# Decoder layer with expert routing: dense group 7 behind listed expert 4, one dense sum behind each listed expert, closing sums chunk by chunk

## The chip, the cores and the metric

The kernel is one program on one core of a Trainium2 chip. The metric is the time of one execution in microseconds of device time. Before the change three executions took 584.37 (the median), 582.62 and 3113.55 us.

## What is computed

One decoder layer for 32 sequences of 128 tokens with 128 features: self-attention, cross-attention with 16 heads over 77 context keys, and a mixture of 8 experts; a residual sum and a layer norm follow each. The change touches the last part only:

```
scores = softmax(xt @ Wr)                      # 4096 tokens, 8 experts
G, idx = top_k(scores.T, 1024)                 # each expert picks 1024 tokens
h   = gelu(X_in @ W1[e] + b1[e])               # 128 -> 512
X_e = h @ W2[e] + b2[e]                        # 512 -> 128
out[idx] += G * X_e                            # sums by token
x = layernorm(x + out)
```

## The kernel before, in words

Each engine has one list of instructions, written out by hand in the order in which it runs them; semaphores order the engines against each other. Nothing is planned by a tool. The last third of the time, from about 362 us of the profiled span, is the expert part.

**Two kinds of experts.** Experts 0 to 6 are *listed*: the tokens each picks are gathered from a table in device memory by indirect DMAs (`gather`, L821, eight of 128 rows), go through both layers, and are scattered into the expert's own tensor `spread[e]` (`scatter`, L834, eight indirect DMAs). Both run from GpSimd's queue. When all eight scatters have landed, SyncE loads `spread[e]` back in token order, in eight chunks of four sequences (`landed`, L691 to L697), and VectorE adds each chunk to the running total `fin` (`add_landed`, L1496). Expert 7 is *dense*: it is computed for all tokens and weighted with zero where a token was not picked. Its work comes in eight *groups* of four sequences: a hidden layer (`dense_hidden`, L1864 on, in the profile L1869; ScalarE applies the gelu), a result (`dense_result`, in the profile L1882), a copy by ScalarE (`dense_copy`, L1061) and a sum by VectorE into `fin` (`dense_add`, L1480, with its two lines L1489 and L1491).

**Where the groups stand.** Groups 0 to 4 (`IN_ROUTING` is 5) are computed during routing. Groups 5, 6 and 7 are placed by the table `TAIL` (L496), which TensorE, ScalarE and VectorE all read: the group's hidden layer stands behind the expert named, and its result between the two halves of the next expert's hidden layer. In the kernel before, group 7 is named with expert 6, the last: no expert follows, so its result stands alone behind expert 6, in PSUM bank 7.

**TensorE's list for a listed expert e**: hidden layer of the first 512 tokens (L1959), the result of a dense group if one is due, hidden layer of the other 512, second layer of the first half (L1981), transposes of the next expert's gathered rows (L1951), the index list of expert e + 3 (L1940), second layer of the second half, the hidden layer of a dense group if one is due. For expert 6 the second layers come out block by block, and VectorE finishes them one by one (`last_results`, L1451, in the profile L1458 and L1461), so that each of its eight scatters can start by itself.

**VectorE's list for a listed expert**: index preparation for expert e + 3, first result (L1470, L1474), additions of expert e - 2's landed chunks 0 to 3 (L1506), second result, chunks 4 to 7, dense sums. Groups 0 and 1 are summed behind expert 0, groups 2 to 4 behind expert 1, groups 5 and 6 behind experts 2 and 3. Behind expert 5 come expert 4's eight chunks, `last_results`, expert 5's eight chunks, and group 7's sum.

**The closing** (L2030 to L2040). For each of eight chunks TensorE adds `fin` ("kept sum", L2035) and the last expert's landed rows ("landed sum", L2039) in a PSUM bank by products with the identity. First all eight kept sums, then all eight landed sums. VectorE takes the statistics of a chunk (L1553 to L1558), GpSimd the power (L857), ScalarE normalizes chunks 0 to 6 (L1108), VectorE chunk 7 (L1564), and SyncE stores each chunk (L703).

Of the kernel before, what the change touches and what calls it, by code (L numbers as in the profile page):

```python
# [14 lines left out]
P = 128  # L15
B = 32
# [10 lines left out]
LISTED = E - 1  # L27
DENSE = E - 1
GROUPS_OF_FOUR = B // 4
BEFORE_GATES = 4  # L30
PER_ROUND = 3
IN_ROUTING = 5
# [79 lines left out]
SB = TOPK // P  # L112
# [88 lines left out]
def decoder_layer(nc, x, ctx_1024, ctx_rest, WqWkWo, Wv, bqkv, bo, W_Q, W_K, W_V, W_O, Wr, W1, b1, W2, b2, out):  # L201
    ctx = ExitStack()
    with ctx:
        def sb(name, shape, dt=F32):
            return ctx.enter_context(nc.sbuf_tensor(name, shape, dt))

        def sem(name):
            return ctx.enter_context(nc.semaphore(name))

        PS = ctx.enter_context(nc.psum_tensor("PS", [P, 8, 512], F32))  # L210
# [5 lines left out]
        ident = sb("ident", [P, P])  # L216
# [31 lines left out]
        fin = sb("fin", [P, B, P])  # L248
# [33 lines left out]
        landed = shared3[:, FC * TOPK:FC * TOPK + TOKENS].rearrange("p (b d) -> p b d", b=B)  # L282
# [161 lines left out]
        idx_done = sem("idx_done")  # L444
# [4 lines left out]
        hid_done = sem("hid_done")  # L449
        ye_full = sem("ye_full")  # L450
        ye_added = sem("ye_added")
        ye_done = sem("ye_done")
# [3 lines left out]
        landed_in = [sem(f"landed_in{c}") for c in range(B // 4)]  # L456
        landed_added = sem("landed_added")
        fin_full = sem("fin_full")
# [33 lines left out]
        def hidden_before(e):  # L492

            return FC * IN_ROUTING + 2 * FC * e + FC * sum(e > k for k in TAIL)

        TAIL = {1: IN_ROUTING, 2: IN_ROUTING + 1, LISTED - 1: IN_ROUTING + 2}  # L496
        CONSTS = 22

        def dense_piece(n):
# [5 lines left out]
                return "result", g, j  # L505
            return ("hidden", g + 1, j // 2) if j % 2 == 0 else ("result", g, j // 2)

        def dense_bank(g):

            return 7 if g == GROUPS_OF_FOUR - 1 else 1 + (g % 2 if g < IN_ROUTING else 1)  # L510

# [25 lines left out]

        ACT_UNITS = list(range(len(SETUP)))  # L540
        DVE_UNITS = [k for k, (kind, _) in enumerate(SETUP) if kind in "MN"]

        def values_pair(at):
# [163 lines left out]

        def sum_of(b):

            return PS[:, b // 4, b % 4 * P:(b % 4 + 1) * P]  # L710

        def blocks_through(e, n):


            return 2 * e + 1 + (n if e == LISTED - 1 else n // 4)
# [146 lines left out]
        def _(act):  # L862
# [188 lines left out]
            def copy_rows(e, h):  # L1051
                act.wait_ge(xeT_full, 2 * e + h + 1)
                act.activation(xeT[:, 512 * h:512 * h + 512], PS[:, 3 + h, :], ACT.Copy).then_inc(xeT_done, 1)  # L1053

            def gelu(k, h, c, bias):

                act.wait_ge(hid_full, k + 1)
                act.activation(hid[:, c, 512 * h:512 * h + 512], PS[:, HID_BANKS[k % len(HID_BANKS)], :], ACT.Gelu,  # L1058
                               bias=b1T[:, bias:bias + 1]).then_inc(hid_done, 1)

            def dense_copy(g):  # L1061

                act.wait_ge(dense_full, g + 1)
                act.activation(xall[:, 4 * g:4 * g + 4, :].rearrange("p b d -> p (b d)"), PS[:, dense_bank(g), :],
                               ACT.Copy).then_inc(dense_out, 1)
# [22 lines left out]
            for e in range(LISTED):  # L1088
# [3 lines left out]
                for n in range(2 * FC):  # L1092
                    h, c = divmod(n, FC)
                    if e in (0, LISTED - 1) and n == FC:
                        copy_rows(e, 1)
                    if n == FC and e - 1 in TAIL:
                        dense_copy(TAIL[e - 1])
                    gelu(hidden_before(e) + n, h, c, FC * e + c)
                if e in TAIL:
                    for c in range(FC):  # L1100
                        gelu(hidden_before(e) + 2 * FC + c, 1, c, FC * DENSE + c)
            dense_copy(GROUPS_OF_FOUR - 1)


            for c in range(B // 4 - 1):
# [7 lines left out]
        def _(dve):  # L1113
# [38 lines left out]
            def link(i):  # L1152
                links[0] += 1
                i.then_inc(chain, 1)
                dve.wait_ge(chain, links[0])
# [248 lines left out]
            g = gates[:, :, :].rearrange("p b e -> p e b")  # L1404
# [25 lines left out]
            def one_hots(e):  # L1430

                if e:
                    dve.wait_ge(list_full, e)
                link(dve.tensor_tensor(hot8[:, :, :], slothi[:, e, :].unsqueeze(2).to_broadcast([P, B, SB]),
                                       iota[:, 0:SB].unsqueeze(1).to_broadcast([P, B, SB]), ALU.is_equal))
                dve.tensor_tensor(tokens[:, :, :, 0], hot8[:, :, :],
                                  iotab[:, :].unsqueeze(2).to_broadcast([P, B, SB]), ALU.mult)
                dve.tensor_scalar(tokens[:, :, :, 1], hot8[:, :, :], pcol[:, 0:1], None, ALU.mult).then_inc(tokens_done, 1)
                for q in range(4):
                    b = B // 4 * q  # L1440
                    dve.tensor_tensor(onehot[:, b:b + B // 4, :], columns.unsqueeze(1).to_broadcast([P, B // 4, P]),  # L1441
                                      slotlo[:, e, b:b + B // 4].unsqueeze(2).to_broadcast([P, B // 4, P]),
                                      ALU.is_equal).then_inc(onehot_done, 1)
# [36 lines left out]
            def dense_add(g, landed_before):  # L1480

                if g == 0:
                    dve.wait_ge(fin_x, 16)
                    dve.wait_ge(b2b_in, 16)
                dve.wait_ge(dense_out, g + 1)
                if landed_before:
                    dve.wait_ge(landed_added, landed_before)
                four = xall[:, 4 * g:4 * g + 4, :]
                link(dve.tensor_tensor(four, four, b2b[:, DENSE:DENSE + 1, :].to_broadcast([P, 4, P]), ALU.add))  # L1489
                for b in range(4 * g, 4 * g + 4):  # L1490
                    i = dve.scalar_tensor_tensor(out=fin[:, b, :], in0=xall[:, b, :], scalar=weight[:, b:b + 1],  # L1491
                                                 in1=fin[:, b, :], op0=ALU.mult, op1=ALU.add)
                i.then_inc(dense_added, 1)
                added[0] += 1
# [25 lines left out]
            for e in range(LISTED - 1):  # L1520
                if e + 3 < LISTED:
                    one_hots(e + 3)
                results(e, 0)
                if e + 3 < LISTED:
                    make_idx(e + 3)
                if e >= 2:
                    add_landed(e - 2, 0, B // 8)
                results(e, 1)
                if e >= 2:
                    add_landed(e - 2, B // 8, B // 4)  # L1530
                if e < 2:
                    for k in range(IN_ROUTING // 2 * e, IN_ROUTING // 2 if e == 0 else IN_ROUTING):
                        dense_add(k, 0)
                if e - 1 in TAIL:
                    dense_add(TAIL[e - 1], B // 4 * (e - 1))
            add_landed(LISTED - 3, 0, B // 4)
            last_results()
            add_landed(LISTED - 2, 0, B // 4)
            dense_add(GROUPS_OF_FOUR - 1, B // 4 * (LISTED - 1))


            def fin_shift(c):
# [27 lines left out]
        def _(pe):  # L1570
# [304 lines left out]
            def dense_result(k, g, h, s, half):  # L1875

                if s == 0 and half == 0:
                    pe.wait_ge(hid_done, k)
                    if g >= 2:
                        pe.wait_ge(dense_out, g - 1)  # L1880
                for c in range(FC // 2 * half, FC // 2 * (half + 1)):
                    i = pe.matmul(PS[:, dense_bank(g), s * P:(s + 1) * P], hid[:, c, 512 * h + s * P:512 * h + (s + 1) * P],  # L1882
                                  w2d[:, c, :], start=(c == 0), stop=(c == FC - 1))
                if s == 3 and half:
                    i.then_inc(dense_full, 1)
# [24 lines left out]
            for r in range(ROUNDS):  # L1910
# [4 lines left out]
                          stop=True).then_inc(summed, 1)  # L1915
# [107 lines left out]
                        for half in range(2):  # L2023
                            dense_hidden(hidden_before(e) + 2 * FC + c, TAIL[e], 1, c, half)

            pe.wait_ge(idx_done, LISTED)
            for s in range(4):
                for half in range(2):
                    dense_result(hidden_before(LISTED), GROUPS_OF_FOUR - 1, 1, s, half)
            pe.wait_ge(ye_done, blocks_through(LISTED - 1, SB - 1))  # L2030
            for c in range(B // 4):
                pe.wait_ge(landed_added, B // 4 * (LISTED - 2) + c + 1)
                if c == B // 4 - 1:
                    pe.wait_ge(dense_added, GROUPS_OF_FOUR)
                pe.matmul(PS[:, c, :], ident[:, :], fin[:, 4 * c:4 * c + 4, :].rearrange("p b d -> p (b d)"),  # L2035
                          start=True, stop=False)
            for c in range(B // 4):
                pe.wait_ge(landed_in[c], 16 * LISTED)
                pe.matmul(PS[:, c, :], ident[:, :], landed[:, 4 * c:4 * c + 4, :].rearrange("p b d -> p (b d)"),  # L2039
                          start=False, stop=True).then_inc(fin_full, 1)  # L2040


def laid_out(inputs):
# [44 lines left out]
```

## Time and profile before

| | us |
|---|---|
| median of the runs shown | 584.37 |
| the profiled execution's own time | 583.43 |
| its span, first to last instruction | 581.6 |
| TensorE busy | 547.3 |
| VectorE busy | 411.6 |
| ScalarE busy | 335.6 |
| GpSimd busy | 259.3 |

The profiled execution took 1.8 us more than its span and 0.94 less than the median. Busy times add up to more than the span, since the engines run beside each other; an engine's share of busy time does not tell whether it sets the end. In the rows below a start is counted from the beginning of the span. In a timeline, the second number is the time from the first to the last instruction of the merged row, the square bracket tells how long the engine sat idle before it and what released it. An f32 matmul appears as two records. The names `shared`, `pn`, `pc` and `pT` are buffers used for several purposes: in the expert part `pT` holds the transposed rows, `pn` an expert's finished results, and `shared` gathered rows, hidden values or landed rows.

### The profile page before, as it was taken

The numbers are of one execution on the slowest core, as the hardware profiler recorded it, in microseconds if no ns is written. First come the engines' busy times: TensorE is split into PE (matmuls) and PEld (weight loads), VectorE is DVE, ScalarE is ACT, GpSimd is POOL, SyncE is SP. The second block draws the span as 40 slices with busy tenths as digits, with TensorE's granted clock in tenths as the row PEclk, the third lists the DMA queues.
The fourth block names the chain that finished last, engine by engine and source line by source line (L and its number), as shares of the span: only waits on it lengthen the run. The fifth ranks groups of instructions, "written<-read, shape, count | busy, mean of one in ns | idle before, by whom it ended". The sixth has DMA issues, their size and how long they took to land.

```text
span 581.6 us, 11403 instructions
## 1 busy us (share of the span) xinstructions
PE 547.3 (94%) x3556; PEld 438.6 (75%) x3556; DVE 411.6 (71%) x1024; ACT 335.6 (58%) x700; POOL 259.3 (45%) x369
## 2 busy tenths in 40 slices
PE   8999999999999999999999989988999999999980
PEld 7868887897888888789887768767578577667730
DVE  3686786787687688678777875679867674549663
ACT  3577776777767777776776553663432534343333
POOL 4123523435343353434435241003777777778632
PEclk9999999999999999999999998899999999999995
DMA  7033442332234023333303302910225262665552
GB/s 243 2 84 91 135 119 37 112 110 84 61 108 127 28 95 116 84 79 116 96 31 103 121 30 90 315 59 16 59 53 152 96 187 63 195 198 188 191 180 108
DMA packets 62150, 63.42 MB, mean 109 GB/s; under 512 B 11809, under 2 KB 48930, under 8 KB 61858
## 3 DMA queue, kind: packets, MB, share of 16 engines
q1 hardware_dynamic: 58096, 55.37, 30.9%
q0 software_dynamic: 3584, 7.58, 4.7%
q8 instruction: 20, 0.33, 0.2%
q14 instruction: 16, 0.13, 0.1%
q10 hardware_dynamic: 434, 0.02, 0.0%
HBM read 36.85 MB, written 26.08 MB: 108 GB/s over the span
## 4 chain that ended last, share of the span: by engine, by line
PE 80%; DVE 11%; ACT 4%; issue 2%; POOL 0%; POOLq 0%; DVEq 0%; ACTq 0%
PE PS L1624 17%; PE PS L1682 10%; PE PS L1654 9%; PE PS L1959 9%; PE PS L1981 9%; PE PS L1670 5%; PE PS L1869 4%; PE PS L1882 4%; DVE csum L1199 1%; DVE pc L1441 1%; ACT shared L914 1%; DVE cmax L1188 1%; PE PS L2035 1%; PE PS L1728 1%; PE PS L1722 1%
## 5 line engine op out<-in xcount | busy, mean ns | idle before, releaser
L790 POOL TENSOR_TENSOR pn<-pc,crcp 128x512 f32<-128x512 f32 (+1 forms) x93 | 80.4, 893 | 69.2 <-DVE crcp L1202 69.2
L1058 ACT ACTIVATE shared<-PS,b1T 128x512 f32<-128x512 f32 x88 | 60.3, 686 | 74.3 <-PE PS L1869 38.1
L830 POOL DMA_INDIRECT shared<-table,idx x56 | 55.9, 999 | 60.0 <-DVE idx L1448 43.6
L1654 PE MATMUL PS<-shared,x1T 128*128 128x512 f32 (+1 forms) x192 | 72.4, 513 | 1.2 <-ACT x1T L929 1.0
L840 POOL DMA_INDIRECT spread<-pn,idx x56 | 59.2, 1058 | 17.1 <-issue 16.1
L1654 PEld LDWEIGHTS PS<-shared,x1T 128*128 128x128 f32 x192 | 35.0, 189 | 37.6 <-issue 35.2
L885 ACT ACTIVATE shared<-PS 128x308 f32<-128x308 f32 x120 | 47.7, 429 | 25.6 <-PE PS L1624 25.2
L1188 DVE TENSOR_REDUCE cmax<-PS 128x16 f32<-128x1232 f32 x31 | 44.7, 1441 | 20.8 <-PE PS L1654 20.4
L1199 DVE TENSOR_REDUCE csum<-pc 128x16 f32<-128x1232 f32 x31 | 44.4, 1432 | 19.4 <-ACT pc L897 19.4
L1959 PE MATMUL PS<-pT,w 128*128 128x512 f32 x112 | 53.6, 611 | 3.3 <-ACT pT L1053 3.3
L1981 PEld LDWEIGHTS PS<-w,shared 128*128 128x128 f32 x448 | 51.7, 192 | 3.7 <-issue 3.1
L1981 PE MATMUL PS<-w,shared 128*128 128x128 f32 x448 | 52.9, 276 | 0.1
L885 ACT ACTIVATE pT<-PS 128x512 f32<-128x512 f32 (+2 forms) x97 | 44.1, 526 | 14.1 <-PE PS L1670 14.1
L809 POOL TENSOR_TENSOR rs<-ve,mhalf 128x2 f32<-128x2 f32 x16 | 11.3, 704 | 80.0 <-DVE ve L1258 80.0
L1193 DVE TENSOR_TENSOR pc<-PS,cmax 128x1232 f32<-128x1232 f32 x31 | 44.6, 1437 | 0.6
L1624 PE MATMUL PS<-cT_hi,heads_hi 128*128 128x308 f32 x128 | 43.9, 343 | 1.0 <-DVE r L1227 0.6
L897 ACT ACTIVATE pc<-pc 128x1232 f32<-128x1232 f32 x31 | 38.1, 1230 | 9.9 <-DVE pc L1193 9.5
L1959 PEld LDWEIGHTS PS<-pT,w 128*128 128x128 f32 x112 | 17.8, 189 | 31.9 <-ACT shared L1058 19.8
L1670 PE MATMUL PS<-ident,pn 128*128 128x128 f32 (+1 forms) x320 | 40.7, 274 | 0.9 <-ACT shared L914 0.5
L1682 PE MATMUL PS<-VOeven,pT 128*128 128x128 f32 (+1 forms) x320 | 38.5, 275 | 1.0 <-ACT pT L885 0.5
L1682 PE MATMUL PS<-shared,pT 128*128 128x128 f32 (+1 forms) x320 | 38.5, 275 | 0.5 <-ACT pT L885 0.5
L1624 PE MATMUL PS<-cT_hi,heads_lo 128*128 128x308 f32 x128 | 39.0, 305 | 0.0
(219 smaller groups left out, 1220.0 us busy)
## 6 DMA issues: line engine op xcount, KB each, us to landing
spread<-zeros SPq DMA_DIRECT2D x112, 128.0 KB, 1.9
shared<-spread SPq DMA_DIRECT2D x56, 256.0 KB, 4.3
xboth<-in_x SPq DMA_DIRECT2D x16, 256.0 KB, 2.6
w<-in_W SPq DMA_DIRECT2D x2, 1792.0 KB, 9.4
rest<-stage SPq DMA_DIRECT2D x56, 52.0 KB
table<-x SPq DMA_DIRECT2D x16, 128.0 KB, 1.9
fin<-table SPq DMA_DIRECT2D x1, 2048.0 KB, 17.9
out_x<-fin SPq DMA_DIRECT2D x8, 256.0 KB, 2.0
```

The source lines that it names most:

```text
L790: pool.tensor_tensor(pn[:, e, at_pn:at_pn + n * (b - a)].rearrange("p (h k) -> p h k", h=n), pc[:, e, :].rearrange("p (h k) -> p h k", h=H ...
L830: pool.indirect_dma_start(xg[:, e % 3, h, :], None, table, bass.IndirectOffsetOnAxis(ap=idx[:, e, h:h + 1], axis=0)).then_inc(gathered[e % ...
L840: pool.indirect_dma_start(spread[e], bass.IndirectOffsetOnAxis(ap=idx[:, e, h:h + 1], axis=0), ye[:, e % 2, h, :], None).then_inc(scattere ...
L885: act.activation(dst, src, ACT.Copy).then_inc(free[bank_of(at, name)], 1)
L1058: act.activation(hid[:, c, 512 * h:512 * h + 512], PS[:, HID_BANKS[k % len(HID_BANKS)], :], ACT.Gelu, bias=b1T[:, bias:bias + 1]).then_inc ...
L1188: dve.tensor_reduce(cmax[:, e, :], s, AX.X, ALU.max).then_inc(cmax_done, 1)
L1624: i = pe.matmul(bank, a, b, start=(n == 0), stop=(n == len(pairs) - 1))
L1654: i = pe.matmul(PS[:, n, 0:b - a], x1T[:, e, :], A[:, 2 * A_SLOT[phase] + e, a:b], start=True, stop=True)
L1670: i = pe.transpose(bank[0:rows, (c - a) * P:(c - a + 1) * P], pn[:, e, n:n + rows], ident[:, :])
L1682: i = pe.matmul(bank[:, 0:P], pT[0:rows, e, c * P:(c + 1) * P], VO[par][0:rows, e, c, :], start=(c == 0), stop=(c == CH - 1))
L1959: pe.matmul(PS[:, HID_BANKS[k % len(HID_BANKS)], :], w1[:, e, c * P:(c + 1) * P], xeT[:, 512 * h:512 * h + 512], start=True, stop=True).th ...
L1981: i = pe.matmul(y_bank(e, h, s), hid[:, c, (4 * h + s) * P:(4 * h + s + 1) * P], w2[:, e, c, :], start=(c == 0), stop=(c == FC - 1))
```

## The change

In the table `TAIL`, group 7 is named with expert 4 instead of expert 6. Its hidden layer then stands behind expert 4's second layer, its result between the two halves of expert 5's hidden layer, in bank 2 like groups 5 and 6, and its copy and its sum follow there; the lines that did this behind expert 6 are gone. Of groups 0 to 4, one is summed behind each of the experts 0 to 4; groups 5, 6 and 7 are summed behind experts 2, 3 and 5. In the closing, only chunk 0's kept sum comes ahead of the wait for expert 6's last results; from then on the order is landed sum 0, kept sum 1, landed sum 1, and so on. `SUM_BANKS` gives the same banks as before.

```diff
-        TAIL = {1: IN_ROUTING, 2: IN_ROUTING + 1, LISTED - 1: IN_ROUTING + 2}
+        TAIL = {1: IN_ROUTING, 2: IN_ROUTING + 1, 4: IN_ROUTING + 2}
...
+        KEPT_FIRST = 1
+        SUM_BANKS = (0, 1, 2, 3, 4, 5, 6, 7)
+
         def dense_bank(g):
-            return 7 if g == GROUPS_OF_FOUR - 1 else 1 + (g % 2 if g < IN_ROUTING else 1)
+            return 1 + (g % 2 if g < IN_ROUTING else 1)
...
-            dense_copy(GROUPS_OF_FOUR - 1)
...
-                if e < 2:
-                    for k in range(IN_ROUTING // 2 * e, IN_ROUTING // 2 if e == 0 else IN_ROUTING):
-                        dense_add(k, 0)
+                if e < IN_ROUTING:
+                    dense_add(e, B // 4 * max(e - 1, 0))
                 if e - 1 in TAIL:
                     dense_add(TAIL[e - 1], B // 4 * (e - 1))
             add_landed(LISTED - 3, 0, B // 4)
             last_results()
             add_landed(LISTED - 2, 0, B // 4)
-            dense_add(GROUPS_OF_FOUR - 1, B // 4 * (LISTED - 1))
...
-            pe.wait_ge(idx_done, LISTED)
-            for s in range(4):
-                for half in range(2):
-                    dense_result(hidden_before(LISTED), GROUPS_OF_FOUR - 1, 1, s, half)
-            pe.wait_ge(ye_done, blocks_through(LISTED - 1, SB - 1))
-            for c in range(B // 4):
+            def kept_sum(c):
                 pe.wait_ge(landed_added, B // 4 * (LISTED - 2) + c + 1)
                 if c == B // 4 - 1:
                     pe.wait_ge(dense_added, GROUPS_OF_FOUR)
-                pe.matmul(PS[:, c, :], ident[:, :], fin[:, 4 * c:4 * c + 4, :].rearrange("p b d -> p (b d)"),
+                pe.matmul(PS[:, SUM_BANKS[c], :], ident[:, :], fin[:, 4 * c:4 * c + 4, :].rearrange("p b d -> p (b d)"),
                           start=True, stop=False)
+
+            def landed_sum(c):
+                pe.wait_ge(landed_in[c], 16 * LISTED)
+                pe.matmul(PS[:, SUM_BANKS[c], :], ident[:, :], landed[:, 4 * c:4 * c + 4, :].rearrange("p b d -> p (b d)"),
+                          start=False, stop=True).then_inc(fin_full, 1)
+
+            pe.wait_ge(idx_done, LISTED)
+            for c in range(KEPT_FIRST):
+                kept_sum(c)
+            pe.wait_ge(hid_done, hidden_before(LISTED))
+            pe.wait_ge(ye_done, blocks_through(LISTED - 1, SB - 1))
             for c in range(B // 4):
-                pe.wait_ge(landed_in[c], 16 * LISTED)
-                pe.matmul(PS[:, c, :], ident[:, :], landed[:, 4 * c:4 * c + 4, :].rearrange("p b d -> p (b d)"),
-                          start=False, stop=True).then_inc(fin_full, 1)
+                if c >= KEPT_FIRST:
+                    kept_sum(c)
+                landed_sum(c)
```

## Rows read from the trace of the kernel before

**Rows 1.** The page: the span.

```profile
span 581.6 us, 11403 instructions
```

**Rows 2.** Chain of waits, 543 to 558: start, length, engine and what.

```profile
543.13 3.64 PE PS L1869 x16
...
551.40 6.87 PE PS L2035 x16
```

**Rows 3.** Timeline of GpSimd and SyncE: scatters, last reload.

```profile
527.19 1.00 POOL L840 DMA_INDIRECT spread<-pn,idx  x1 [0.30 <-issue]
...
531.21 1.50 POOL L840 DMA_INDIRECT spread<-pn,idx  x1 [0.30 <-issue]
...
539.56 0.97 POOL L840 DMA_INDIRECT spread<-pn,idx  x1 [0.30 <-DVE pn L1461]
...
549.24 1.26 POOL L840 DMA_INDIRECT spread<-pn,idx  x1 [0.30 <-issue]
...
551.82 3.65 SPq L697 DMA_DIRECT2D shared<-spread  x8
```

**Rows 4.** Line L697's issues between 552 and 556 us.

```profile
L697 SPq DMA_DIRECT2D shared<-spread x8: 328/430/432, 551.8 to 555.0; - x8
...
DMA to landing us min/median/max: 3.1/5.8/6.4
```

**Rows 5.** Timeline of the closing, all engines.

```profile
558.11 7.03 PE L2039 MATMUL PS<-shared,ident 128*128 128x512 f32 x16
...
559.24 0.89 DVE L1553 BATCH_NORM_STATS2 stf<-PS 128x6 f32<-128x128 f32 x4 [5.30 <-PE PS L2039]
...
562.25 10.40 ACT L1108 ACTIVATE fin<-PS,nmf,rsf 128x128 f32<-128x128 f32 x28 [10.22 <-DVE nmf L1545]
...
569.55 0.88 DVE L1553 BATCH_NORM_STATS2 stf<-PS 128x6 f32<-128x128 f32 x4
```

**Rows 6.** Timeline of TensorE: routing, experts 1 to 2, behind expert 4.

```profile
361.27 3.76 PE L1869 MATMUL PS<-xall,w1d 128*128 128x256 f32 x8
...
447.40 3.80 PE L1869 MATMUL PS<-xall,w1d 128*128 128x256 f32 x16
452.46 3.89 PE L1959 MATMUL PS<-pT,w 128*128 128x512 f32 x8 [1.26 <-ACT pT L1053]
456.19 3.73 PE L1882 MATMUL PS<-w2d,shared 128*128 128x128 f32 x32
459.76 3.79 PE L1959 MATMUL PS<-pT,w 128*128 128x512 f32 x8
...
512.69 7.66 PE L1959 MATMUL PS<-pT,w 128*128 128x512 f32 x16
```

**Rows 7.** Timeline of VectorE: a dense sum's start and end; experts 3, 5, 6.

```profile
434.31 0.69 DVE L1489 TENSOR_TENSOR xall<-xall,b2b 128x512 f32<-128x512 f32 x1
...
436.09 0.42 DVE L1434 TENSOR_TENSOR hot<-slothi,iota 128x256 bf16<-128x256 int32 x1
...
492.12 0.70 DVE L1470 TENSOR_TENSOR PS<-PS,b2b 128x512 f32<-128x512 f32 x1 [8.15 <-PE PS L1981]
...
524.76 0.69 DVE L1474 TENSOR_TENSOR pn<-PS,shared 128x512 f32<-128x512 f32 x1
...
529.38 6.10 DVE L1506 TENSOR_TENSOR fin<-fin,shared 128x512 f32<-128x512 f32 x10
535.81 1.33 DVE L1506 TENSOR_TENSOR fin<-fin,shared 128x512 f32<-128x512 f32 x2 [0.33 <-DMA shared<-spread]
...
537.38 0.35 DVE L1461 TENSOR_SCALAR pn<-PS,shared 128x128 f32<-128x128 f32 x1
```

**Rows 8.** Stretches: length, five engines' busy time, granted clock, DMA.

```profile
360.00:360.50 0.50, 0.50 (x5) 0.50 (x5) 0.41 (x2) 0.03 (x1) 0.00 (x0) 0.75 0.37 78
...
367.00:368.00 1.00, 1.00 (x7) 0.69 (x6) 0.39 (x6) 0.69 (x1) 0.00 (x0) 0.96 0.90 387
...
568.50:569.00 0.50, 0.00 (x0) 0.00 (x0) 0.47 (x4) 0.50 (x3) 0.50 (x1) 0.50 0.00 0
```

More of the change, by code:

```diff
@@ L708, in sum_of @@
         def sum_of(b):
-            return PS[:, b // 4, b % 4 * P:(b % 4 + 1) * P]
+            return PS[:, SUM_BANKS[b // 4], b % 4 * P:(b % 4 + 1) * P]
         def blocks_through(e, n):
```

## The prediction

> **What bounds the kernel now.** I read the page first, then the chain of waits for its last hundred microseconds, then the timelines of TensorE, VectorE, GpSimd and SyncE over the expert stage, and last the granted clock. The page gives a span of 581.6 us [rows 1]; what sets its end is in the chain. It runs over TensorE nearly without a break: expert 6's work, dense group 7's hidden layer (543.13) and result, sixteen kept-sum passes, two for each f32 sum (551.40 to 558.27), then the first landed sum [rows 2]. Only then does it pass to VectorE's statistics. So up to there every microsecond of TensorE work delays the end. The last reload of rows has its first issue at 551.82 us, and its first chunk takes 3.1 us to land: 554.9. It then waits 3.2 us for TensorE to get through the kept sums, so that its sum starts at about 558.2 [rows 2, 3, 4, 5]. That wait is what could be won.
>
> **What moves.** Group 7's 16 + 32 matmul records, 8 kept sums and 8 landed sums are TensorE's work in both kernels. What changes is what lies beside it. Before, group 7 and the kept sums (543 to 558 us) lie beside the last scatter and the reload (539.56 to 554.9), which need nothing of TensorE once expert 6's last y block is out. After, group 7 stands before expert 5's and 6's results, and so before that scatter.
>
> **Step 1, group 7 in the middle: +8.63 us for all of expert 5's and 6's results.** Groups 5 and 6 show the price. The hidden layer behind expert 1 starts at 447.40 and expert 2's first hidden matmul at 452.46: 5.06 us, of which 1.26 is TensorE waiting for ScalarE, whose copies of the gathered rows queue behind four gelus. The result between expert 2's halves takes 456.19 to 459.76: 3.57 us [rows 6]. Where no group stands there (behind expert 4 now), TensorE starts the next hidden matmuls with no idle at 512.69 [rows 6], so nothing absorbs this. Bounds: 7.2 us if the ScalarE wait were covered, 8.63 as seen.
>
> **Step 2, the sums on VectorE: little.** One dense sum costs 434.31 to 436.09, 1.78 us [rows 7]. Groups 1 to 4 are spread from behind experts 0 and 1 to one behind each of experts 1 to 4. Behind experts 2 and 3 there are then two of them, 3.6 us, where VectorE sits idle 8.15 us before expert 3's first result [rows 7]; I cost this at nothing, and without that idle it would be those 3.6 us late. Group 7's sum is the one that counts: behind expert 5's second result VectorE makes twelve chunk additions (the last four of expert 3, all eight of expert 4), and the dense sum is put between the four and the eight, ahead of `last_results`. VectorE is late there already: the additions start at 529.38, wait 0.33 us for a landing and end at 537.14, and only then is expert 6's first y block taken up, done at 537.38 + 0.35 = 537.73 [rows 7]. Adding 1.78 and taking off the 0.33, which the delay covers, block 0 is done at 537.73 + 8.63 + 1.45 = 547.8. Bounds: 0 if landings are later than VectorE, 1.78 whole. TensorE's second half of expert 6 waits for block 0 too; I cost that at nothing, since the scatters behind it are paced by GpSimd.
>
> **Step 3, GpSimd, scatters: +8.35 us.** Before, GpSimd's queue has a backlog: expert 5's scatter starts at 527.19, 1.74 after its first result at 525.45, expert 6's at 539.56, 1.83 after block 0 [rows 3, 7]. After, it has slack: expert 5's scatter can start at 525.45 + 8.63 = 534.1, and eight at 1.3 to 1.8 us end by about 545.7, before 547.8. So expert 6's scatter starts at 547.9, 8.35 later than before, and with the same 10.94 us from the first start (539.56) to the last end (550.50) it ends at 558.85. The 1.8 is the spacing beside VectorE's additions (1.50 us for one, 0.97 otherwise) [rows 3]. Bounds: 8.35 - 1.75 = 6.6 if GpSimd's backlog hides its share and the ScalarE wait is mild, 9.9 if three more of the eight are stretched by 0.52. The Trainium skill, SBUF — State Buffer, "A bandwidth-pool intuition that's wrong", gives about 3100 ns for a DMA of GpSimd's queue that overlaps a VectorE copy, against 620 alone; by that figure three more stretched ones would cost an estimated 7.4 us. The trace shows 1.50 against 0.97 [rows 3], and I go by it.
>
> **Step 4, reload and first sum: +5.0 us.** First issue 551.82 + 8.35 = 560.2, landed 563.3, one sum 6.87/8 = 0.86 us and a start 0.1 later: VectorE's statistics start at 564.24 instead of 559.24 [rows 2 to 5].
>
> **Step 5, chunk by chunk: +1.7 us.** Only chunk 0's kept sum is done ahead. For each of the other seven TensorE does kept and landed sum, 1.72 us, between landings; before it did 0.86, and VectorE set the pace with (569.55 - 559.24)/7 = 1.473 us a chunk [rows 5]. TensorE becomes the bound by 7 x 0.245 = 1.7. The eight landings end some 10 us after the first issue: the last issue at 555.0 and 6.4 us at most [rows 4], one every 0.9 us from 554.9, faster than either. ScalarE's four per chunk fit as well: 28 in 10.40 us, 1.49 a chunk [rows 5].
>
> **Step 6, the clock: +2.9 us.** After chunk 0's kept sum, near 554, TensorE has nothing to do until 563.3. The trace shows what idling does: the last matmul ends at 558.11 + 7.03 = 565.14, and by 568.5, 3.4 us later, the granted clock is 0.50 (1.2 GHz) where it was 1.00 (2.4 GHz) [rows 5, 8]. So the closing sums begin at 1.2 GHz. The one low stretch inside the kernel lasts from 360.25 (half of a stretch with mean 0.75) to 367.1 (a stretch with mean 0.96), 6.8 us, and the last 5.8 of it under dense f32 matmuls, begun at 361.27 [rows 6, 8]. At half speed for 5.8 us, 2.9 us are lost, all on TensorE's path now. Bounds: 0 (no fall), 3.4 (the whole 6.8), and as an extreme 15 x 0.86 = 12.9 if it never rises. The Trainium skill, TensorE: Matmul & The Clock Gate, under "HAM oscillation", warns that a matmul loop that waits for DMA is throttled anew and starts each time cold; it speaks against this change, and the trace agrees by its 0.50 after the last matmul.
>
> **Sum.** 5.0 + 1.7 + 2.9 = 9.6. Chunk 7's statistics start at 564.24 + 12.03 + 2.9 = 579.2 instead of 569.55; what follows (the last aggregation, power, scaling, the store and the program's end) stays. The profiled execution took 583.43 us: 583.43 + 9.6 = **593.0 us**. It is 0.94 below the median shown, 584.37; I leave that in the range. The forecast's own range: low 583.43 + 3.25 + 1.7 = 588.4, high 583.43 + 6.55 + 1.7 + 3.4 = 595.1.
>
> **Rivals.**
> - **Clock stays up** (chance 0.15): as above without step 6, 590.1 us. For it: the gaps of 1.26 us among the experts cost no clock, and the idle time may come out shorter. Against: some 9 us of idle, where 3.4 were enough.
> - **Clock stays low through the closing** (0.08): 583.43 + 6.7 + 12.9 = 603.0 us. For it: waits on landings between sums. Against: sums follow each other without a gap once two chunks have landed, and that kind of work raised it at 367.1.
> - **VectorE and GpSimd late** (0.10): the denser additions behind expert 5 stretch scatters and the last blocks, 2 to 4 us more, 595 to 597. For it: 1.50 against 0.97 [rows 3]; against: only the last additions overlap expert 6's scatter.
> - **Not slower** (0.07): GpSimd's queue, not TensorE, sets the experts' end, and the added TensorE time vanishes in its backlog. The reload still starts at 551.82, chunk 0 is summed at 555.8 instead of 559.1, and the end is 583.43 - 3.3 + 1.7 = 581.8 us. It decides only if the backlog exceeds 8.6 us; the rows show 1.74 and 1.83 [rows 3, 7]. That the group does not move at all is no case: TensorE, ScalarE and VectorE all read the table in which expert 4 takes the last expert's place.
>
> The forecast gets the remaining 0.60. Two per cent, about what a measurement of this kernel can tell from no change, is 11.7 us, that is 595.1. Above it: rival three of the list mostly (0.07), rival two (0.08) and the forecast's upper end with the 0.94 added (0.12): slower 0.27. Faster: no case reaches 571.8, and I leave 0.02 for what no row shows. Within 2%: 0.71. The range reaches from 587.5 to 597.0: it leaves out the not-slower case, the low clock throughout, and a few hundredths at the edges.
>
> **What would show it.** Group 7's hidden and result matmuls between about 512.7 and 525 us, with one TensorE wait near 1.26 us; expert 6's first scatter near 547.9 and the last reload's first issue near 560.2; TensorE idle for some 9 us before its first landed sum; granted clock 0.50 when the sums begin; statistics 1.72 us apart or more instead of 1.47. Wrong would be: scatter's start shifted by far less than 8 us, a clock of 1.00 in the closing, or statistics still 1.47 us apart.

## The result and the profile after

The changed kernel takes 592.46 us in the median of 10 executions, the kernel before 585.92 beside it; the ratio is 1.013, with a 95% interval from 1.010 to 1.016. The ratio compares means and leaves out one far slower execution of each kernel (1501.68 and 3113.55 us). Timed once more it was 592.88 against 583.74, ratio 1.0145 (1.010 to 1.019). It is slower, by less than 2%. The forecast was 593.0, 9.6 us over the profiled execution of before; the changed kernel's profiled execution took 592.79 us, with a span of 591.0.

The two profiled executions are compared from a row that stands ahead of everything that the change touches: expert 0's first hidden matmul, at 413.20 us before and at 412.21 after. Why it is 0.99 earlier is told in the last section. The kernel before, timelines of TensorE and VectorE:

```profile
413.20 3.89 PE L1959 MATMUL PS<-pT,w 128*128 128x512 f32 x8 [0.74 <-ACT pT L1053]
...
572.18 1.37 DVE L1564 TENSOR_SCALAR fin<-PS,mvf,rsf 128x128 f32<-128x128 f32 x4 [1.06 <-POOL rsf L857]
```

From that matmul to VectorE's last scaling it was 158.98 us and is now 581.54 - 412.21 = 169.33: 10.35 us more. The first two views of the changed kernel show group 7 in its new place. This is TensorE's timeline:

```profile
412.21 3.89 PE L1959 MATMUL PS<-pT,w 128*128 128x512 f32 x8 [0.74 <-ACT pT L1056]
...
511.71 3.80 PE L1869 MATMUL PS<-xall,w1d 128*128 128x256 f32 x16
516.78 3.89 PE L1959 MATMUL PS<-pT,w 128*128 128x512 f32 x8 [1.26 <-ACT pT L1056]
520.50 3.73 PE L1882 MATMUL PS<-w2d,shared 128*128 128x128 f32 x32
524.07 3.79 PE L1959 MATMUL PS<-pT,w 128*128 128x512 f32 x8
```

Group 7 costs 516.78 - 511.71 = 5.07 and 524.07 - 520.50 = 3.57 us there, as groups 5 and 6 did [rows 6], the wait of 1.26 us for ScalarE among them. The chain of waits (start, length, engine, what) then leaves TensorE for 27 us; in the kernel before it left it ahead of the statistics for less than a microsecond at a time (0.70 us of ScalarE at 539.22) [rows 2]:

```profile
511.88 3.65 PE PS L1869 x16
...
520.67 3.57 PE PS L1882 x32
...
539.48 0.70 DVE xall L1491
...
546.55 0.36 DVE pn L1463
...
547.18 0.97 POOL spread L843
...
556.72 2.74 DMA spread<-pn,idx
559.48 3.10 DMA shared<-spread
...
562.71 2.05 PE PS L2035 x2
564.76 1.71 PE PS L2030 x2
...
569.43 0.86 PE PS L2035 x2
...
577.19 0.90 DVE stf L1553 x4
```

Read downwards: the group, its sum on VectorE (539.48), expert 6's first finished block (546.55), eight scatters of GpSimd, the last one's landing, the reload, and only then the closing sums. From 547 to 562.7 us the end is set by GpSimd and transfers; in the kernel before the same transfers lay beside TensorE's group 7 and kept sums. The timelines of TensorE and VectorE show the closing:

```profile
562.71 2.05 PE L2035 MATMUL PS<-shared,ident 128*128 128x512 f32 x2 [9.33 <-DMA shared<-spread]
...
564.87 0.89 DVE L1553 BATCH_NORM_STATS2 stf<-PS 128x6 f32<-128x128 f32 x4 [7.52 <-PE PS L2035]
568.21 0.89 DVE L1553 BATCH_NORM_STATS2 stf<-PS 128x6 f32<-128x128 f32 x4 [1.83 <-PE PS L2035]
570.33 0.89 DVE L1553 BATCH_NORM_STATS2 stf<-PS 128x6 f32<-128x128 f32 x4 [0.54 <-PE PS L2035]
572.04 0.89 DVE L1553 BATCH_NORM_STATS2 stf<-PS 128x6 f32<-128x128 f32 x4
...
578.91 0.89 DVE L1553 BATCH_NORM_STATS2 stf<-PS 128x6 f32<-128x128 f32 x4
581.54 1.37 DVE L1564 TENSOR_SCALAR fin<-PS,mvf,rsf 128x128 f32<-128x128 f32 x4 [1.06 <-POOL rsf L860]
```

TensorE sat idle 9.33 us before its first landed sum, which starts at 562.71. The statistics start 3.34 us apart at first and 1.72 at the end, where it was 1.47 [rows 5]. Stretches of the changed kernel (length, busy time of PE, PEld, DVE, ACT and POOL, then the granted clock, the DMA share and GB/s) give the reason for the 3.34:

```profile
556.00:557.00 1.00, 0.00 (x0) 0.00 (x0) 0.91 (x2) 0.00 (x0) 0.69 (x2) 0.50 0.09 33
...
564.00:566.00 2.00, 2.00 (x3) 0.71 (x3) 1.10 (x7) 0.00 (x0) 0.00 (x0) 0.50 0.91 312
...
568.00:569.00 1.00, 1.00 (x3) 0.48 (x2) 0.79 (x4) 0.00 (x0) 0.00 (x0) 0.58 0.03 12
569.00:570.00 1.00, 1.00 (x4) 0.41 (x3) 0.71 (x7) 0.18 (x1) 0.19 (x1) 1.00 0.00 0
```

The clock is at its lower level, 1.2 GHz, when the sums begin, and comes back at 568.84 (0.84 of that stretch at 0.50 gives its mean of 0.58). From 562.71 to there, 6.1 us, the sums run at half speed: 1.71 us each where it is 0.86 later.

### The profile page after: what moved, and what is told of

It is laid out like the page before. It is cut to its first block, busy times and chain, and to the rows that moved or that the text cites. A ratio compares the mean times of both kernels' runs of the same rounds, so it can differ in the third digit from the quotient of the medians.

```text
span 591.0 us, 11407 instructions
## 1 busy us (share of the span) xinstructions
PE 549.2 (93%) x3556; PEld 438.5 (74%) x3556; DVE 411.8 (70%) x1024; ACT 335.5 (57%) x700; POOL 258.7 (44%) x369
## 4 chain that ended last, share of the span: by engine, by line
PE 77%; DVE 11%; ACT 4%; issue 3%; POOL 1%; DMA 1%; POOLq 0%; DVEq 0%; ACTq 0%
PE PS L1624 17%; PE PS L1682 10%; PE PS L1654 9%; PE PS L1959 8%; PE PS L1981 7%; PE PS L1670 5%; PE PS L1869 4%; PE PS L1882 4%; DVE csum L1201 1%; PE PS L2035 1%; DVE pc L1443 1%; POOL spread L843 1%; ACT shared L917 1%; DVE cmax L1190 1%; PE PS L1728 1%
## 5 line engine op out<-in xcount | busy, mean ns | idle before, releaser
L833 POOL DMA_INDIRECT shared<-table,idx x56 | 54.1, 965 | 59.0 <-DVE idx L1450 42.5
L843 POOL DMA_INDIRECT spread<-pn,idx x56 | 60.5, 1080 | 26.4 <-issue 15.8
L1472 DVE TENSOR_TENSOR PS<-PS,b2b 128x512 f32<-128x512 f32 x12 | 8.4, 700 | 48.0 <-PE PS L1981 46.9
```

The source lines that it names most:

```text
L833: pool.indirect_dma_start(xg[:, e % 3, h, :], None, table, bass.IndirectOffsetOnAxis(ap=idx[:, e, h:h + 1], axis=0)).then_inc(gathered[e % ...
L843: pool.indirect_dma_start(spread[e], bass.IndirectOffsetOnAxis(ap=idx[:, e, h:h + 1], axis=0), ye[:, e % 2, h, :], None).then_inc(scattere ...
```

## The experiments

All stretches below, and those that the expectations name, go from expert 0's first hidden matmul to VectorE's last scaling, so that what happens ahead of the change doesn't enter. Four landmarks of each trace, in us from that first matmul:

| kernel | last reload's first issue | first statistics | last scaling | against before |
|---|---|---|---|---|
| before | 138.6 | 146.0 | 158.98 | |
| changed | 147.3 | 152.7 | 169.33 | +10.35 |
| changed, second trace | 147.0 | 152.3 | 168.10 | +9.12 |
| sums spread only | 137.6 | 146.0 | 158.97 | 0.0 |
| closing only | 138.5 | 142.8 | 157.39 | -1.59 |
| move only | 147.2 | 151.8 | 165.03 | +6.05 |
| move only, second trace | 147.0 | 151.5 | 164.42 | +5.44 |
| changed, dummy products | 147.6 | 152.5 | 167.04 | +8.06 |
| changed, group 7's sum late | 145.6 | 150.8 | 167.35 | +8.37 |
| move, three costs off | 145.6 | 150.4 | 163.36 | +4.38 |
| before without group 7 | 138.6 | 142.9 | 155.80 | -3.18 |
| changed without group 7 | 138.5 | 143.8 | 158.91 | -0.07 |
| four kept sums first | 137.3 | 142.6 | 156.48 | -2.50 |

How far one trace can be trusted: the two of the changed kernel are 1.23 us apart at the end, those of the move alone 0.61; and the last reload's first issue lies at 137.3 to 138.6 in the kernel before and the three kernels that change only its early sums or its closing. A difference of about a microsecond between two single traces shows little.

**The sums of groups 0 to 4 alone.**

```diff
-                if e < 2:
-                    for k in range(IN_ROUTING // 2 * e, IN_ROUTING // 2 if e == 0 else IN_ROUTING):
-                        dense_add(k, 0)
+                if e < IN_ROUTING:
+                    dense_add(e, B // 4 * max(e - 1, 0))
```

> The kernel before with only groups 0 to 4's sums spread, one behind each of experts 0 to 4, on VectorE. Theory (VectorE has idle time there): from expert 0's first hidden matmul to the last scaling 158.98 us as before, within 0.3, the time unchanged, ratio 1.000. Rival (two sums in a row behind experts 2 and 3 delay results, or an earlier place in the list delays the index lists): 1 us or more.

158.97 us and a median of 583.46 against 583.74, ratio 0.999 (0.996 to 1.003). This third of the change does nothing to the time, as forecast; that it is VectorE's idle time which takes the two sums up was the forecast's reason, and no run removes it. The last reload starts 1.0 us earlier in this trace without any gain at the end: before the change that wait ends behind the kept sums.

**The closing alone.** On the kernel before; group 7 stays at the end.

```diff
-            for c in range(B // 4):
+            def kept_sum(c):
...
-            for c in range(B // 4):
...
+            def landed_sum(c):
...
+            for c in range(1):
+                kept_sum(c)
+            for c in range(B // 4):
+                if c >= 1:
+                    kept_sum(c)
+                landed_sum(c)
```

> The kernel before, with group 7 left at the end, and only the closing changed: kept sum 0, then landed sum 0, kept sum 1, landed sum 1 and so on. Theory: TensorE is busy with group 7 until 551.2, so the clock stays at 1.00; landed sum 0 runs at the landing of chunk 0 (554.9) instead of 558.1, statistics of chunk 0 start near 556 instead of 559.2, then 1.72 us apart instead of 1.47: chunk 7's start near 568, 1.5 us earlier than before; the time 1 to 2 us below the kernel before, ratio 0.997. Rival (chunk by chunk is a loss by itself): the time is 2 us or more above the kernel before. Rival (the clock falls here as well, by the wait for the landing): 1.71 us for a landed sum, time 2 to 3 above.

Its timelines:

```profile
412.69 3.89 PE L1959 MATMUL PS<-pT,w 128*128 128x512 f32 x8 [0.74 <-ACT pT L1053]
...
554.27 1.12 PE L2040 MATMUL PS<-shared,ident 128*128 128x512 f32 x2 [2.51 <-DMA shared<-spread]
...
555.50 0.89 DVE L1553 BATCH_NORM_STATS2 stf<-PS 128x6 f32<-128x128 f32 x4 [2.06 <-PE PS L2040]
...
567.45 0.89 DVE L1553 BATCH_NORM_STATS2 stf<-PS 128x6 f32<-128x128 f32 x4
570.08 1.37 DVE L1564 TENSOR_SCALAR fin<-PS,mvf,rsf 128x128 f32<-128x128 f32 x4 [1.06 <-POOL rsf L857]
```

TensorE waits 2.51 us and its granted clock stays at 1.00 (1.12 us for the first sum's row). The statistics start 3.2 us earlier and are 1.71 us apart, so 1.59 us are left at the end. Median 583.12 against 583.56, ratio 0.997 (0.995 to 1.000). In the trace the order of the closing is by itself a small gain, and the times, whose interval reaches to 1.000, refute that it is a loss by itself.

**The move alone.** On the changed kernel, all kept sums, then all landed sums; and the changed kernel once more beside it.

```diff
-        KEPT_FIRST = 1
+        KEPT_FIRST = 8
```

> The changed kernel with its closing sums in the old order: all eight kept sums, then all eight landed sums (KEPT_FIRST = 8). It isolates the move of group 7. Theory (group 7 delays the last scatter by 8 us; chunk by chunk costs 1.7; idle TensorE costs the clock): kept sums run between 552 and 558 us as VectorE's additions come, then TensorE idles some 4.5 us before landed sum 0 near 562.7, now 0.86 us each warm or 1.71 cold. Statistics then pace at about 1.47 once warm: chunk 7's start near 575 to 576.5 instead of 578.9, the time 2.5 to 4 us below the changed kernel, so 588.5 to 590, still 3 to 5 above the kernel before. Rival (the closing order is what costs everything, the move nothing): the time is that of the kernel before, 584 to 586. Rival (the order costs nothing): 592.5, as the changed kernel.

> The move-only kernel once more, timed beside the changed kernel on one chip, since its first timing had four executions. Theory (the order of the closing sums and the longer low clock cost 4.3 us, as the traces say): median 3.5 to 4.5 us below the changed kernel's. Rival (the traces' difference is an accident of where the clock fell): less than 2 us.

> The changed kernel once more, beside the move-only kernel on one chip. Theory: from expert 0's first hidden matmul to the last scaling 168.5 to 170 us, ratio to the kernel before 1.013 to 1.017. Rival: another trace of it differs by 2 us or more in that stretch, by another length of the low clock in the closing.

The first timing, with four executions, gave 592.48 us and missed what was expected. The second, beside the changed kernel, gave 588.87 (11 executions) against 592.88: 4.0 us less. The traces have 4.30 and 4.91 against the changed kernel's first trace, 3.07 and 3.68 against its second. Why the first timing missed is seen in the last section: the executions of one kernel can fall in two groups some 3 us apart, and three of those four (591.96, 592.99, 594.75) lie in the later group, where four of the eleven do (592.8 to 594.0, the other seven 588.3 to 590.2). The second trace of the move alone:

```profile
413.33 3.89 PE L1959 MATMUL PS<-pT,w 128*128 128x512 f32 x8 [0.74 <-ACT pT L1056]
...
553.39 7.11 PE L2030 MATMUL PS<-fin,ident 128*128 128x512 f32 x16 [1.47 <-DVE fin L1508]
563.61 1.95 PE L2035 MATMUL PS<-shared,ident 128*128 128x512 f32 x4 [3.11 <-DMA shared<-spread]
...
575.13 0.88 DVE L1553 BATCH_NORM_STATS2 stf<-PS 128x6 f32<-128x128 f32 x4
```

With the eight kept sums done in the waiting time TensorE idles 3.11 us, not 9, and the clock did not fall. In the first trace, with 3.27 us of idle, it fell 0.8 us after the landed sums had begun, which cost little, since VectorE's 1.48 us a chunk cover a landed sum at half speed nearly (1.71). So the changed kernel's closing order, a gain of 1.6 us where group 7 fills the wait, is a loss of about 4 (3.1 to 4.9 by the traces) where it does not.

**The clock.** On the changed kernel, behind kept sum 0:

```diff
+            for _ in range(40):
+                pe.matmul(PS[:, 7, 0:P], ident[:, :], ident[:, :], start=True, stop=True)
```

> The changed kernel with 40 dummy identity products of 128x128 into a free bank right behind kept sum 0, which fill most of TensorE's 9 us of idle time and compute nothing that is used. Theory (the low clock at the start of the closing costs 2.9 to 3.1 us): granted clock 1.00 when landed sum 0 begins, every sum 0.86 us, chunk 7's statistics start 3 us earlier, the time near 589.5. Rival (the low clock is hidden, because landings or VectorE set the pace of the first chunks): time 592 to 593 though the clock is 1.00.

```profile
557.97 9.09 PE L2042 MATMUL PS<-ident 128*128 128x128 f32 x80
568.17 1.10 PE L2035 MATMUL PS<-shared,ident 128*128 128x512 f32 x2 [1.11 <-DMA shared<-spread]
...
569.38 0.89 DVE L1553 BATCH_NORM_STATS2 stf<-PS 128x6 f32<-128x128 f32 x4 [8.28 <-PE PS L2035]
...
581.33 0.89 DVE L1553 BATCH_NORM_STATS2 stf<-PS 128x6 f32<-128x128 f32 x4
```

From the first landed sum to the last chunk's statistics it takes 581.33 - 568.17 = 13.16 us; in the changed kernel 578.91 - 562.71 = 16.20. The low clock costs 3.04 us of the end, and the rival that it is hidden falls. In the second trace of the changed kernel it lasted less long, and the same stretch is 581.04 - 565.68 = 15.36, so that it costs 2.20 there:

```profile
565.68 2.04 PE L2035 MATMUL PS<-shared,ident 128*128 128x512 f32 x2 [8.96 <-DMA shared<-spread]
...
581.04 0.89 DVE L1553 BATCH_NORM_STATS2 stf<-PS 128x6 f32<-128x128 f32 x4
```

Against the first trace the whole stretch is only 2.29 us shorter with the dummy products, because chunk 0 landed later here: the first landed sum starts 151.26 us after the first hidden matmul, in the changed kernel 150.50. Median 590.26, ratio 1.010 (1.006 to 1.014).

**Group 7's sum on VectorE.** On the changed kernel:

```diff
-                if e - 1 in TAIL:
+                if e - 1 in TAIL and e < 5:
                     dense_add(TAIL[e - 1], B // 4 * (e - 1))
...
             add_landed(LISTED - 2, 0, B // 4)
+            dense_add(GROUPS_OF_FOUR - 1, B // 4 * (LISTED - 1))
```

> The changed kernel with group 7's sum on VectorE moved from between expert 5's second result and the last results to behind expert 5's landed additions, as before the change. Theory (that sum delays the last results, and with them the last scatter, by 1.4 to 1.8 us): expert 6's first scatter starts 1.4 us earlier against expert 5's first scatter (13.94 us between them in the changed kernel, 12.5 here), the last reload likewise, the time 1 to 1.9 below the changed kernel, near 591. Rival (landings or TensorE set the last results' start): distance stays 13.9 and the time 592.5.

Timeline of GpSimd, expert 5's first scatter and expert 6's:

```profile
536.61 1.19 POOL L843 DMA_INDIRECT spread<-pn,idx  x1 [7.50 <-DVE pn L1476]
...
549.28 0.96 POOL L843 DMA_INDIRECT spread<-pn,idx  x1 [0.67 <-DVE pn L1463]
```

12.67 us between them instead of 13.94: 1.27 less. The second trace of the changed kernel has 13.93 as well, and the kernel of the next experiment 12.67, so this delay is real. Its price at the end is less sure: the last reload starts 1.7 us earlier and the end comes 1.98 earlier than in the first trace of the changed kernel, but only 1.4 and 0.75 earlier than in the second. Median 590.55, ratio 1.010 (1.007 to 1.013).

**All three taken off.** Group 7's sum late as above, and on top of it:

```diff
-        KEPT_FIRST = 1
+        KEPT_FIRST = 8
...
-            for c in range(KEPT_FIRST):
+            for c in range(KEPT_FIRST - 1):
                 kept_sum(c)
+            for _ in range(8):
+                pe.matmul(PS[:, 7, 0:P], ident[:, :], ident[:, :], start=True, stop=True)
+            kept_sum(KEPT_FIRST - 1)
```

> The changed kernel with three of the four suspected costs taken off together: group 7's sum late on VectorE, all kept sums ahead of the landed sums, and eight dummy identity products (not used) ahead of the last kept sum to shorten TensorE's idle time. What stays is the move of group 7 itself. Theory (costs add up: move about 3 us over the kernel before, sum 1.3 to 2, order and clock 4 to 5): from expert 0's first hidden matmul to VectorE's last scaling 162 to 163.5 us, against 158.98 before and 169.33 changed; the time 3 to 4.5 above the kernel before. Rival (the costs cover one another): 165 us or more.

163.36 us, 5.97 less than changed and 4.38 over before; median 587.38, ratio 1.006 (1.004 to 1.009). The three costs together are close to what they are one by one: 4.3 to 4.9 for the order with its clock and 2.0 for the sum make 6.3 to 6.9, where 5.97 were found. Against the second trace of the changed kernel it is 3.1 to 3.7 and 0.75, together 3.8 to 4.4, where 4.74 were found. So they add up within what the traces can tell. What is left, 4.38, is the move by itself.

**Group 7 left out, at either place.** With its entry in the table go its copy and its sum; the first pair of lines is of the kernel before, the second of the changed one.

```diff
-        TAIL = {1: IN_ROUTING, 2: IN_ROUTING + 1, LISTED - 1: IN_ROUTING + 2}
+        TAIL = {1: IN_ROUTING, 2: IN_ROUTING + 1}
...
-        TAIL = {1: IN_ROUTING, 2: IN_ROUTING + 1, 4: IN_ROUTING + 2}
+        TAIL = {1: IN_ROUTING, 2: IN_ROUTING + 1}
```

> The kernel before with group 7's hidden layer, result, copy and sum left out (its share of the output is missing). It prices group 7 at its old place. Theory (there it lies beside the scatter and the reload): only the 3.2 us by which the kept sums are late can be won, so from expert 0's first hidden matmul to the last scaling 155.5 to 156.5 us against 158.98. A low clock can take up to 3 of it, since TensorE is idle for a while ahead of the reload. Rival (TensorE's work counts fully there too): 8.3 us less, 150.7.

> The changed kernel with group 7's hidden layer, result, copy and sum left out (its share of the output is missing). It prices group 7 at its new place. Theory (there it delays the last scatter fully, less what GpSimd's backlog of 1.7 to 1.8 us hides, plus VectorE's sum): from expert 0's first hidden matmul to the last scaling 160.0 to 161.5 us against 169.33, so 8 to 9.3 less, while the closing still starts at a low clock and goes 1.72 us a chunk. Rival (the place makes no difference; the closing order costs the rest): 3 us less, 166.

At its old place group 7 costs 3.18 us of 8.3 us of TensorE time; at its new place 169.33 - 158.91 = 10.42 for 8.64 us (9.19 by the second trace of the changed kernel), its sum on VectorE and a shorter low clock without it included. The last reload's first issue tells it best: leaving the group out changes nothing before (138.6 both) and 8.8 us after (147.3 to 138.5). This pair settles the main question: the same work is covered by scatters and reload at one place and delays them at the other. SyncE's row and VectorE's first statistics of the changed kernel without group 7:

```profile
554.03 3.65 SPq L700 DMA_DIRECT2D shared<-spread  x8
...
559.39 0.89 DVE L1553 BATCH_NORM_STATS2 stf<-PS 128x6 f32<-128x128 f32 x4 [5.04 <-PE PS L2035]
561.53 0.89 DVE L1553 BATCH_NORM_STATS2 stf<-PS 128x6 f32<-128x128 f32 x4 [0.62 <-PE PS L2035]
```

158.91 is 1.1 us below the lower end of what was expected of it: the second chunk follows after 2.14 us already, since the clock came back within some 3 us of the first landed sum here, not 6.

**A version that uses what was found.** On the kernel before:

```diff
-            for c in range(B // 4):
+            def kept_sum(c):
...
-            for c in range(B // 4):
...
+            def landed_sum(c):
...
+            for c in range(4):
+                kept_sum(c)
+            for c in range(B // 4):
+                landed_sum(c)
+                if c + 4 < B // 4:
+                    kept_sum(c + 4)
```

> The kernel before with only its closing changed: kept sums 0 to 3 first, then landed sum c, kept sum c + 4 by turns, and the last four landed sums in a row. Theory (TensorE has 3.7 us between group 7's result and chunk 0's landing, room for four kept sums, and the rest cost 0.25 us a chunk only four times): landed sum 0 at the landing as in the closing-only kernel, chunk 7's statistics 2.3 to 3.3 us earlier than before; from expert 0's first hidden matmul to the last scaling 156 to 156.7 us against 158.98, the time 2.3 to 3 below the kernel before, ratio 0.995 to 0.996. Rival (VectorE's or ScalarE's pace gives it back): 158 us or more.

```profile
550.46 3.60 PE L2035 MATMUL PS<-fin,ident 128*128 128x512 f32 x8
553.90 1.02 PE L2040 MATMUL PS<-shared,ident 128*128 128x512 f32 x2
```

TensorE goes from the four kept sums to the first landed sum without idling. The trace has 156.48 us, 2.50 under the kernel before, as expected. Its reload starts 1.3 us earlier than in the kernel before, by chance; that helps little, since the kept sums end where the landing would be with the usual start: the first landed sum starts 141.5 us after the first hidden matmul, and 138.6 + 3.1 is 141.7. The median is 582.64 against 583.59, ratio 0.997 (0.995 to 1.000), where 0.995 to 0.996 was expected. By the ratio its gain is at the edge of what the times can tell. It is clearer within the two groups of the last section: its earlier six executions take 580.6 to 581.6 us where those of the kernel before take 582.5 to 584.8, its later six 583.7 to 586.2 where those take 585.7 to 587.4. The medians of the groups are 2.2 and 1.4 us apart.

## Why the prediction held, and where its steps missed

The mechanism held: group 7 delays the last scatter, the chain passes through scatters and reload, and the closing begins at the low clock. The total of 593.0 lies closer to the profiled execution's 592.79 than the steps do, and that is luck: behind the landmark 10.35 us were added where 9.6 were forecast, and ahead of it 0.99 us were saved that have nothing to do with the change.

One sentence of the prediction is too strong: that up to the first landed sum every microsecond of TensorE work delays the end. Taking away 8.3 us of it (the kernel before without group 7) brings 3.18, the wait that the same paragraph names.

**Step 1**, group 7 in the middle, +8.63: the trace has 5.07 + 3.57 = 8.64.

**Step 2**, sums on VectorE. Spreading the early sums costs nothing, as forecast. Group 7's sum was put at 1.45 us; it costs 1.27 at the first scatter, and 0.75 to 2.0 at the end. TensorE's wait for block 0, costed at nothing, was 0.31 us.

**Step 3**, scatters +8.35: the first scatter of expert 6 is 547.18 - 412.21 = 134.97 us after the first hidden matmul, before it was 126.36 [rows 3]: +8.61. GpSimd was idle 2.44 us ahead of it, so its backlog was gone, as said. The scatters beside VectorE's additions take 1.0 to 1.5 us in all these traces. The 3100 ns of the Trainium skill (SBUF — State Buffer, "A bandwidth-pool intuition that's wrong") are for a VectorE copy, and no scatter beside these additions came near them.

**Step 4**, reload and first sum, +5.0: the reload's first issue is 8.65 later, not 8.35, and the first statistics 6.62 later. 0.86 of that is the first sum at half speed, which the forecast had counted in step 6. The other 0.76 us beyond 5.0 are the amount by which this term was mis-sized: 0.3 from step 3, 0.14 between landing and sum, and the rest in the first sum, whose row is 2.05 us long where a later one at half speed takes 1.71.

**Step 5**, chunk by chunk, +1.7: spacing of 1.72 us where the clock is up, as forecast. With dummy products the eight statistics take 581.33 - 569.38 = 11.95 us where it was 10.31 [rows 5]: +1.64. The closing-only kernel shows the same 1.71 with the opposite sign of the whole.

**Step 6**, the clock, +2.9: 3.04 by the pair with and without dummy products, 2.20 with the second trace of the changed kernel. So it is no constant: from the first landed sum on the clock stays low for 6.1 us in the first trace and for 4.4 in the second, and the forecast's 5.8 was taken from a single stretch. The Trainium skill, TensorE: Matmul & The Clock Gate, "HAM oscillation", said that a wait for DMA leads to a cold start; the trace agrees by 0.50 from 556 us on and 9.33 us of idle. Not every such wait did it here: behind 2.51 us (the closing alone) and 3.11 us (the move alone, second trace) the sums ran at 1.00.

In all 10.35 us in the first trace of the changed kernel and 9.12 in the second, against the one trace of the kernel before; forecast 9.6. **The rivals:** that the clock stays up, or stays low throughout, is refuted by the stretches; that GpSimd's queue absorbs the move, by the reload's 8.65; that VectorE and GpSimd make it 2 to 4 us worse, by the same row, 0.3 beyond the forecast. The not-slower rival would have needed more than 8.6 us of backlog.

The medians lie 6.5 and 9.1 us apart in two timings where the traces have 10.35 and 9.12. Most of this is the two groups of the last section: in the first timing five of nine ordinary executions of the kernel before lie in the later group and two of nine of the changed one, so that the medians compare a later execution with an earlier one. Earlier group against earlier group it is 592.13 against 583.10 us, 9.0 apart, and 592.54 against 583.28 in the second timing, 9.3 apart. What stays open is why the low clock in the closing lasts longer in one execution than in the other.

## What to carry to other kernels

Work on the busiest engine is not worth the same at each place: ahead of a chain of transfers it delayed them in full, beside them 8.3 us of it cost 3.2, so put filler work where the engine would wait, not where its list looks tidy. When work is taken out of such a wait, ask what the idle engine does to its clock, and what order of the work behind it was good only because the wait was full. To tell small edits apart, measure in the trace from a landmark just ahead of the edit to the end, and take a second trace before you believe a microsecond.

## What the hardware showed beside this

The granted clock falls during routing, in a part that no kernel here changes, and where it falls and for how long differs between executions of the same code. It was low from 360.25 to 367.1 us in the kernel before [rows 8] and from 360.6 to 364.0 in the changed one. A router matmul ahead of it starts at about the same time in both, the first row of counts behind it 0.98 us apart; this is the 0.99 us by which the two profiled executions differ ahead of the change. TensorE's timelines, the kernel before and then the changed one:

```profile
359.87 1.55 PE L1692 MATMUL PS<-wr,xall 128*128 128x8 f32 x8 [0.47 <-ACT xall L885]
...
367.45 0.17 PE L1912 MATMUL PS<-count,group 128*128 128x7 bf16 x1
```

```profile
359.96 1.29 PE L1692 MATMUL PS<-wr,xall 128*128 128x8 f32 x8 [0.47 <-ACT xall L888]
...
366.47 0.17 PE L1912 MATMUL PS<-count,group 128*128 128x7 bf16 x1 [0.43 <-DVE above L1385]
```

Expert 0's first hidden matmul starts at 412.1 to 413.3 us in eight of the thirteen traces taken and at 415.6 to 416.9 in the other five. The five are late before routing already: the identity product at line 1819 of the changed kernel starts at 358.4 to 359.3 us in the eight, at 361.3 or 361.4 in four of the five and at 363.7 in the last. What they have in common is a second low clock, near the start: the mean of 10 to 20 us is 0.83 in those four and 0.53 in the last, and 1.00 in all eight early ones. Stretches of the changed kernel, first and second trace:

```profile
10.00:20.00 10.00, 9.62 (x84) 8.98 (x84) 6.19 (x17) 5.40 (x15) 1.00 (x4) 1.00 0.28 95
```

```profile
10.00:20.00 10.00, 9.46 (x64) 8.86 (x65) 4.61 (x11) 4.83 (x14) 1.44 (x5) 0.83 0.35 129
```

The executions timed fall in two groups as well. Of the 22 of the kernel before beside the second timing of the changed one, 12 lie between 582.5 and 584.0 us and 10 between 585.7 and 587.9, with none between. The mean granted clock of the whole execution is 0.979 to 0.987 in each of the 12 and 0.974 to 0.978 in each of the 10. So the two spreads, both about 3 us, very likely have one cause, a low clock near the start in some executions; where the clock fell in those without a trace is not known, and why it falls in some and not in others stays open. It is why a difference of 2 us is seen in these traces and hardly in the medians.
